# Two heads per 32-row group of the probability-value bank, and extra bf16 matmuls around the barrier between two layers

### Which function is being tuned?

```python
x = _layernorm(x + _L0_attn_ref(...))      # gated linear attention, 8 heads
x = _layernorm(x + _L0_ffn_ref(...))       # fp8-quantized linear layer
x = _layernorm(x + _L1_attn_ref(...))      # 16 heads of 8, on spike counts
x = _layernorm(x + _L1_ffn_ref(...))       # shared and routed experts
# _L0_ffn_ref: one scale for the whole tensor
amax = jnp.max(jnp.abs(x)); scale = jnp.minimum(FP8_MAX / jnp.maximum(amax, 1e-12), FP8_MAX)
# _L1_attn_ref
q_agg, k_agg, v_agg = (lif_mean(q), lif_mean(k), lif_mean(v))
scores = jnp.einsum('bhqd,bhkd->bhqk', q_agg, k_agg) / jnp.sqrt(jnp.float32(Hd))
attn = jax.nn.softmax(scores, axis=-1)
out = jnp.einsum('bhqk,bhkd->bhqd', attn, v_agg)
out = out.transpose(0, 2, 1, 3).reshape(B, S, D)
return out @ o_w + o_b
```

### What was edited?

Ahead of the pipeline 44 matmuls of 512 bf16 columns are written into bank 6, and 16, 8 and 10 more at three places of steps -1 and 0. Groups g and g+1 now accumulate into the same columns of bank 4: the stationary window of an odd group begins 16 columns earlier in `va`, whose unused columns are zero, so that its result lands in rows 16 to 31 of the 32-row group. One turn per batch, after all four groups, takes the place of two; the reciprocal and the product with it read the turned tile in its new order.

```diff
+HW = 16
-        tq = sb("tq", [P, QG, C * 4, 32]); rd = sb("rd", [P, QG, C * 4]); on = sb("on", [P, C * 4, QG, HD])
+        tq = sb("tq", [P, 2 * C * 4, 2, HW]); rd = sb("rd", [P, 2 * C * 4, 2]); on = sb("on", [P, C * 4, QG, HD])
...
             pe.wait_ge(r1_sb, B)
+            def idle(n):
+                for _ in range(n):
+                    nc.tensor.matmul(bank[6][:, :], identb[:], lpT[:, 0:4, :].rearrange("p n t -> p (n t)"), start=True, stop=True)
+
+            idle(44)
...
                 pe.wait_ge(e_sb, i * 8 + 2 * g + 2)
-                if g == 2:
-                    pe.wait_ge(tr_sb, i * 2 + 1)
                 if g == 0 and not (isinstance(i, int) and i < 1):
-                    pe.wait_ge(tr_sb, i * 2)
+                    pe.wait_ge(tr_sb, i)
                 for c in range(C):
+                    flat = va[:, par, c].rearrange("p h r -> p (h r)")
                     for q in range(4):
-                        ins = nc.tensor.matmul(bank[4][32 * q:32 * q + 32, (g % 2) * S:(g % 2 + 1) * S],
-                                               va[:, par, c, 4 * q + g, :], ee[:, g % 2, q, c, :],
-                                               start=(c == 0), stop=(c == C - 1), skip_group_check=True)
+                        first = 32 * (4 * q + g) - HW * (g % 2)
+                        ins = nc.tensor.matmul(bank[4][32 * q:32 * q + 32, (g // 2) * S:(g // 2 + 1) * S],
+                                               flat[:, first:first + 32], ee[:, g % 2, q, c, :],
+                                               start=(g % 2 == 0 and c == 0), stop=(g % 2 == 1 and c == C - 1),
+                                               skip_group_check=True)
...
                     score(i, par, 0)
+                    if ahead and not behind:
+                        idle(10)
...
                     ins.then_inc(f_ps, 1)
+                    if not core:
+                        idle(16)
...
                     ins.then_inc(vv_ps, 1)
+                    if not core:
+                        idle(8)
...
-            def turn(i, pair):
-                dve.wait_ge(pv_ps, i * 4 + 2 * pair + 2)
+            def turn(i):
+                dve.wait_ge(pv_ps, i * 4 + 4)
                 if not (isinstance(i, int) and i < 1):
                     dve.wait_ge(aT_sb, i)
-                V.transpose(tq[:, 2 * pair:2 * pair + 2].rearrange("p g b r -> p (g b r)"), bank[4][:, :]).then_inc(tr_sb, 1)
+                V.transpose(tq[:].rearrange("p n j r -> p (n j r)"), bank[4][:, :]).then_inc(tr_sb, 1)
...
                 if behind:
-                    turn(cc, 1)
+                    turn(cc)
...
-                    dve.wait_ge(tr_sb, cc * 2 + 2)
+                    dve.wait_ge(tr_sb, cc + 1)
...
-                if core and (behind or not ahead):
-                    turn(i, 0)
...
-                    if core and not behind:
-                        turn(i, 0)
```

More of the change, by code:

```diff
@@ L1238, in step @@
                     heads.meet()
-                    heads.link(V.tensor_tensor(on[:].rearrange("p b g d -> p g b d"), tq[:, :, :, 0:HD],
-                                               rd[:].unsqueeze(3).to_broadcast([P, QG, C * 4, HD]), ALU.mult))
+                    heads.link(V.tensor_tensor(on[:].rearrange("p b (s j) d -> p s b j d", s=2),
+                                               tq[:, :, :, 0:HD].rearrange("p (s b) j d -> p s b j d", s=2),
+                                               rd[:].rearrange("p (s b) j -> p s b j", s=2).unsqueeze(4)
+                                               .to_broadcast([P, 2, C * 4, 2, HD]), ALU.mult))
                 if ahead:
```

### What does the profiler show before the change?

How to read it: one execution, slowest core, us unless ns; L and a number is a source line. 1 busy time by engine, 2 the same in 40 slices (tenths; PEclk the granted TensorE clock), 3 DMA queues, 4 the chain that set the end, 5 groups by cost and what they waited for, 6 DMA issues and landing times.

```text
span 339.8 us, 6901 instructions
## 1 busy us (share of the span) xinstructions
PE 276.9 (81%) x2220; PEld 179.3 (53%) x2220; DVE 209.9 (62%) x678; ACT 182.1 (54%) x391; POOL 112.5 (33%) x183
## 2 busy tenths in 40 slices
PE   0987999999999999314558789999999999989583
PEld 0963657667565675202133345656465565658462
DVE  3136553543425444464698787979798887967663
ACT  1357444354453445001675687778868877772330
POOL 2001350624516151101111124453726454444441
PEclk9999999999999999955597999999999999999698
DMA  8800000000000000000000000000000000000001
GB/s 259 280 0 2 0 18 1 17 16 0 15 0 15 15 0 0 2 0 0 0 1 2 0 3 3 0 17 1 15 0 15 0 18 2 1 17 16 3 0 31
DMA packets 8391, 6.70 MB, mean 20 GB/s; under 512 B 769, under 2 KB 7681, under 8 KB 8369
## 3 DMA queue, kind: packets, MB, share of 16 engines
q1 hardware_dynamic: 7648, 5.04, 4.8%
q10 hardware_dynamic: 720, 1.38, 1.3%
HBM read 5.37 MB, written 1.05 MB: 19 GB/s over the span
## 4 chain that ended last, share of the span: by engine, by line
PE 51%; DVE 24%; issue 8%; POOL 7%; ACT 5%; DMA 2%; DVEq 1%; POOLq 0%; ACTq 0%; SPq 0%
PE bank L387 9%; PE bank L410 8%; PE bank L631 6%; PE bank L499 5%; DVE n L1099 3%; PE bank L360 3%; PE bank L343 3%; PE bank L438 2%; PE bank L398 2%; PE bank L486 2%; DMA gT<-x_dram 2%; DVE pp L1044 2%; PE bank L401 2%; ACT ee L721 2%; DVE tq L1123 1%
## 5 line engine op out<-in xcount | busy, mean ns | idle before, releaser
L721 ACT ACTIVATE ee<-bank 128x512 f32<-128x512 f32 x128 | 66.9, 604 | 7.4 <-PE bank L463 7.2
L499 PE MATMUL bank<-x3T,wup 128*128 128x256 f32 x160 | 42.4, 395 | 0.4 <-ACT cB L737 0.4
L486 PE MATMUL bank<-ee,va 128*32 128x256 f32 x512 | 37.1, 410 | 4.2 <-DVE tq L1123 4.1
L865 POOL TENSOR_TENSOR hc<-hb,cB 128x256 f32<-128x256 f32 x28 | 22.0, 786 | 35.0 <-DVE hb L1186 22.9
L499 PEld LDWEIGHTS bank<-x3T,wup 128*128 128x128 f32 x160 | 27.7, 190 | 9.1 <-issue 5.8
L387 PE MATMUL bank<-xT,amat 128*128 128x256 f32 x128 | 30.7, 391 | 1.5 <-ACT vs L679 1.5
L682 ACT ACTIVATE gT<-bank 128x512 f32<-128x512 f32 x32 | 19.1, 597 | 22.2 <-PE bank L387 22.2
L1044 DVE TENSOR_TENSOR pp<-bank,dd 128x512 f32<-128x512 f32 x32 | 20.6, 686 | 16.7 <-PE bank L410 16.7
L410 PE MATMUL bank<-gT,xT 128*128 128x512 f32 x64 | 30.2, 594 | 0.4 <-DVE fromT L979 0.4
L828 POOL TENSOR_TENSOR toT<-lpT,cst 32x1024 bf16<-32x1024 f32 (+1 forms) x14 | 26.2, 1892 | 1.6 <-issue 1.0
L733 ACT ACTIVATE th<-bank 128x256 f32<-128x256 f32 x40 | 15.3, 386 | 21.3 <-PE bank L499 21.1
(11 more groups left out here) (193 smaller groups left out, 542.6 us busy)
## 6 DMA issues: line engine op xcount, KB each, us to landing
gT<-x_dram SPq DMA_DIRECT2D x2, 512.0 KB, 8.2
xs<-x_dram SPq DMA_DIRECT2D x8, 128.0 KB, 2.1
out_dram<-yo SPq DMA_DIRECT2D x8, 128.0 KB, 1.8
wup<-wup_dram SPq DMA_DIRECT2D x1, 640.0 KB, 5.4
wqT<-wqT_dram ACTq DMA_DIRECT2D x1, 512.0 KB, 4.5
wkT<-wkT_dram ACTq DMA_DIRECT2D x1, 512.0 KB, 5.5
wdn<-wdn_dram SPq DMA_DIRECT2D x1, 320.0 KB, 5.7
wqkvo<-wqkvo_dram SPq DMA_DIRECT2D x1, 256.0 KB, 4.8
```

What stands on the lines that cost most here:

```text
L486: ins = nc.tensor.matmul(bank[4][32 * q:32 * q + 32, (g % 2) * S:(g % 2 + 1) * S], va[:, par, c, 4 * q + g, :], ee[:, g % 2, q, c, :], sta ...
L499: ins = nc.tensor.matmul(bank[bk][:, n * S:(n + 1) * S], wup[:, k, n, :], x3T[:, par, :], start=True, stop=True)
L721: ins = nc.scalar.activation(ee[:, g % 2, q], bank[q][:, :].rearrange("p (c t) -> p c t", c=C), ACT.Exp, scale=1.0 / (STEPS * STEPS * floa ...
L865: nc.gpsimd.tensor_tensor(hc[:, k], hb[:, k], cB[:, k - 1], ALU.mult).then_inc(hc_sb, 1)
```

### What were the times without the change?

| | us |
|---|---|
| timed runs, median of 3 | 349.98 |
| timed runs, lowest to highest | 341.47 to 350.32 |
| profiled execution, its own time | 341.61 |
| span of its instructions | 339.8 |
| busy: TensorE, VectorE, ScalarE, GpSimd | 276.9, 209.9, 182.1, 112.5 |

### Faster or slower?

Change in run time: +2.6%.

| | before | after |
|---|---|---|
| median, us | 347.43 (4 runs) | 351.62 (4 runs) |
| lowest to highest, us | 341.47 to 350.32 | 350.81 to 354.37 |
| ratio, 95% interval | | 1.0265 [1.0201, 1.033] |
| profiled execution, its own time, and span, us | 341.61, 339.8 | 354.37, 352.5 |
| busy: TensorE, VectorE, us | 276.9, 209.9 | 300.7, 206.0 |

The change made the kernel slower by 2.65%, some 9 us.

The account below looks back on a forecast made before the run. Limits in turn: a serial VectorE chain at the barrier, VectorE and the low clock for two steps, then a nearly full TensorE. 341.6 + 8.5 - 3.2 - 4.5 = 342.4, stated as 343.5 us for possible longer executions, range 335 to 352.

Parts of the forecast that it names:

- The delay of the fills: Between the xmax transpose and that of the quantized rows, 44 matmuls take 11.6 us against 3.1 idle: 8.5 us of delay.
- The gain from the shared bank: Sixteen turns of 0.706 us become eight: 0.5 us in six steps, 1 to 2 in the first two, together 4.5.
- What the clock gives back: At full clock, half the 2.07 us query and key product, 0.7 of smaller pieces, 1.5 in two steps: about 3.2 us.
- The prediction's own way to slower: Clock stays at 0.50 through all 44 matmuls, 18.8 us, and nothing comes back: about 353 us; chance of slower 0.21.

### Why was the prediction wrong?

**The outcome and its cause.** The forecast was 343.5 us, a change within 2%. The kernel became slower, ratio 1.0265 [1.0201, 1.033]; that its median, 351.6 us, lies just under the upper end of the forecast's range, 352, is owed to no term of the sum. The cause is the 44 extra matmuls at the barrier, between layer one and the steps behind it. They stand ahead of the transpose of the quantized rows in TensorE's order, and the wait there was only 3.1 us long, while they took 12.0. From the transpose for the whole tensor's maximum (the xmax transpose) to that of the quantized rows the kernel before took 3.61 us and the changed one 12.14. With the 44 alone, the later fills left out, the ratio was 1.025 [1.0171, 1.0328]; with all fills out and the shared bank kept it was 1.0049 [0.9965, 1.0133]; with 7 in place of 44 it was 1.0053 [0.9971, 1.0135].

**The delay of the fills: right.** The prediction took ten fills at the low clock level and 34 at the high one, 11.6 us, and a delay of 8.5 us. (34 at its 0.21 us make 7.1 and not 7.3, so 11.4; the spacing measured below gives 7.3.) Measured: 11.8 us on the chain and 8.53 us. The clock was 0.50 until 151 us and 1.00 from 152, so about 11 fills ran at the low level. In the run with 7 fills, all at the low level, they followed each other every 0.426 us ((3.19 - 0.635) / 6, the last one's own 0.635 us taken off); at the high level 14 did so every 0.216 us ((3.19 - 0.379) / 13). The Trainium skill, "TensorE: Matmul & The Clock Gate", section "Wait — 56ns, not 53.3ns?", gives 426.7 and 215.7 ns for 512 columns, and the traces agree. The order is plain as well: q, the quantized rows, was ready at 150.07 us, and its transpose began at 158.75, behind the last fill. The same page of the Trainium skill, section "Step-by-step: what each phase is for", says that matmuls stay in program order and only weight loads are pulled ahead; on the order of the matmuls the trace agrees.

**The gain from the shared bank: the step that failed first.** The prediction booked 4.5 us: 0.5 us in each of six steady steps, the rest in the first two. With the shared bank alone, no fills, the ratio was 1.0049 [0.9965, 1.0133], which leaves room for a gain of 0.35%, 1.2 us, at most, and a steady step went from 19.09 to 19.07 us: 0.02 us where 0.5 was booked. The prediction saw the turn (VectorE's transpose of the bank, 0.706 us) ahead of the chain to the last hidden block and took it off that chain. But the tanh that the next VectorE instruction needs came no earlier: VectorE waited 0.46 us for it where it had turned before, and TensorE still waited 0.68 us for the hidden block. Of the 1.5 us booked for the first two steps, step 0, where VectorE was busy 4.8 of 5 us, gave 0.7 us (14.92 to 14.21), one turn's length; step 1 became 1.7 us longer (17.46 to 19.18), with a mean clock of 0.82 in place of 0.87. TensorE's idle time ahead of the probability-value products did fall, from 4.2 to 1.7 us. But in step 0 TensorE's busy time rose by 0.8 us at a mean clock of 0.64 in place of 0.73, and in step 1 its whole idle time rose from 4.4 to 5.3 us.

**What the clock gives back: the second step that failed.** Booked were 3.2 us. Steps -1 and 0 did become 2.71 us shorter, but 0.7 of that the shared bank brings without fills. Then the clock fell again from 175 us on, with 0.50 from 195 to 200, and step 1 took 21.16 us in place of 17.46, at a mean clock of 0.72 in place of 0.87. The three steps together went from 48.18 to 49.17 us. The same three took 49.18 us with the shared bank and no fills: what the fills gave in steps -1 and 0, 2.0 us, was lost in step 1, 2.0 us. The prediction counted the time at the high level as won and didn't ask whether the later, light stretches would lose it again. They did in every variant with fills: even where the clock never fell at the barrier (15 fills ahead of the xmax transpose, 14 behind) it was 0.50 from 170 to 175 us.

**The level.** The forecast sum was 342.4 us against a profiled 341.6, from + 8.5 - 7.7. Without the 7.7 us it is 350.1, and the four runs were 350.8 to 354.4. The prediction's own way to slower had two halves: that the clock would stay low through all 44 (it didn't; it rose within 5 us) and that nothing would come back from the clock (so it was). Nor is the second half enough: the 353 us of that case still has the bank's 4.5 us taken off (341.6 + 15.7 - 4.5), and with the clock rising and nothing but its 3.2 us missing the sum would be 345.6. The missing gain of the bank had to come to it, and no case of the prediction was without that gain.

**What stays open.** Where the clock falls in steps 0 to 2 differs between variants and executions, and moved step 1 between 17.17 and 21.54 us, each read from one profiled execution. Both kernels with all 78 fills had the long ones. No run shows why. Of the 12.7 us between the two profiled spans, 3.7 came there and 3.2 ahead of the barrier and at the end, in code that the change doesn't touch.

### What carries over to other kernels?

Matmuls that only keep the clock up must be shorter than the wait that they fill, at the clock level that holds when they begin, because what follows them in TensorE's order waits for the last of them. Here 29 of them, placed in the two waits on either side of the transpose while the clock was still high, cost no time on the chain and, with the 34 later ones, left the kernel 3.4 us under the same kernel without fills (2.0 us of it in a step whose length no run explains), whereas 44 placed in the second wait alone, 3.1 us long, cost 8.5 us. A VectorE instruction taken out of a step is worth its length only if what VectorE needs next is already there: look for the wait that appears in its place.

### What did the runs show of the hardware?

The same instructions met different clock levels in different executions: from 20 to 24 us, ahead of all that was changed, the granted clock was 1.00 in the profile before and 0.50 in the one after, and the xmax transpose was reached 1.09 us later. In the profiles with 7 fills and with the 44 alone it was reached 3.5 us later than in the one before, at a clock of 0.78 from 20 to 30 us and 0.83 from 30 to 40 us where that had 1.00: the same code, and a difference of about 1% of the kernel's time. Steps -1 and 0 kept TensorE busy only in part, and the clock fell in step 0 behind 20 us at 1.00 (155 to 175 us in the kernel after; TensorE busy 3.25 of 5 us from 165 and 3.49 of 5 from 170, no single wait over 0.93 us from 160 on), so a high clock bought ahead isn't kept through a stretch that is light itself.
